# First gate product of a layer taken chunk by chunk behind the turned rows, with two zero matmuls in place of five

## The chip, the cores and the metric

One Trainium2 chip, all 8 cores, each with its own program and no traffic between cores. The metric is the device time of the slowest core in microseconds (us), as the median of several runs.

## What is computed

The reference is a macaron block on x of shape (4, 256, 256): half a transformer layer with a mixture of experts, gated linear attention, and the same half layer again with the same weights.

```python
x = x + 0.5 * ffn(layernorm(x))        # layer 0
x = x + gla(layernorm(x))
x = x + 0.5 * ffn(layernorm(x))        # layer 1

def ffn(x):
    h = rmsnorm(x, ln1_w)
    x = x + causal_attention(h) @ wo               # 16 heads of 128
    t = rmsnorm(x, ln2_w)
    cw = top6(softmax(t @ gate_w.T))               # 16 experts, 176 wide
    hh = silu(t @ eg_w[e].T) * (t @ eu_w[e].T)     # gate and up
    routed = sum_e cw[e] * hh @ ed_w[e].T
    shared = silu(t @ sg_w.T) * (t @ su_w.T) @ sd_w.T
    return x + routed + shared
```

## The kernel before

A core makes one tile of 128 rows of the output (half a sequence). Where attention needs the sequence's other rows, it computes those too: in layer 0 both tiles of a sequence (t = 0 the past, t = 1 its own), in layer 1 only its own tile. Work is in fp32 precision by splits: each operand is a rounded high part (fp32r) and the rest, its low part. A product is three passes: high rows by low weights, high rows by high weights, low rows by high weights. Rows of 256 elements are turned (transposed) into two chunks of 128 (DC = 2), so each pass is two matmuls.

The order on every engine is written by hand, and semaphores tie the engines together. What lies around the change, once in each layer (L = 0 and 1), between attention and experts:

- TensorE ends `project_out` (L1491), then VectorE (DVE) adds the residual in `rms_norm` (L1040, one instruction for each tile) into Y. TensorE meanwhile runs two matmuls on zeros (`keep_warm`, L1327, 128x512 in bf16, into a bank that nobody reads) and then turns each tile's two chunks with the identity (`transpose_z`, L1343). There are two tiles in layer 0 and one in layer 1.
- ScalarE (ACT) copies each turned chunk, scaled by the norm's weight, as the high part (`hT_high`, L586): each of its two instructions raises the semaphore `hT_hi` by 1. Then it makes the sum of squares (L731), from which GpSimd (POOL) makes the root (L519, L520) that the gate's tanh needs as its scale (semaphore `rms_scaled`).
- VectorE makes the low part of each chunk (`hT_low`, L886) once ScalarE has done both chunks of that tile. Each instruction raises `hT_ready` by 1.
- TensorE, after the turns, runs five more zero matmuls, and then `gate(L, 0)` and `up(L, 0)`. A unit is a pair of a group g of expert columns and a tile t. Group 0 is the shared expert, 352 columns wide; its up product is 368 wide, with the 16 router logits beside it. Units follow as `UNITS` lists them: in layer 0 these are (0,0), (0,1), (1,0), (6,0) and so on, 18 in all, in layer 1 nine. For each: gate, up, and later `transpose_hidden` (L1595) and `down` of earlier units.
- `gate` waits, for the first unit of each tile, through `wait_hT_high` until both chunks of the high part are there (hT_hi at 2 x (n + 1), n the tile's number among the norms). After the four passes on high rows it waits for both chunks of the low part (`rest`), and makes the last two.
- Of the weights, those of most groups are kept from layer 0 on (kept_h, kept_l). Groups 6, 7 and 8 pass through a ring (ring_h, ring_l): ScalarE rounds a piece (L597) and GpSimd subtracts to get its low part (L497), in the order of the planned schedule. The ring's sixth to eighth pieces that this touches are named 6d, 7g, 7u, and 8u: group and part (gate, up, down). ScalarE takes 6d up only after `hidden_high` of unit 1.

Of the kernel before, what the change touches and what calls it, by code (L numbers as in the profile page):

```python
# [27 lines left out]
P = 128  # L28
NB, S, D = 4, 256, 256
TILES, DC = S // P, D // P  # L30
# [7 lines left out]
WIDTHS = [2 * I] + [(2 if g in NARROW else 3) * P for g in range(1, 9)]  # L38
# [50 lines left out]
NORM_AT = {kt: n for n, kt in enumerate(NORMS)}  # L89
FFN_NORMS = (1, 4)  # L90
FIRST_OWN, PAST_NORM = (0, OWN), (3, 0)
Z_AT = {kt: n for n, kt in enumerate(kt for kt in NORMS if kt[0] not in FFN_NORMS and kt not in (FIRST_OWN, PAST_NORM))}
QUERY_TILES = (range(TILES), (OWN,))
# [104 lines left out]
def program(nc, x_in, front_in, att_in, gu_in, dn_in, mask_in, sums_in, out):  # L198
    ctx = ExitStack()
    with ctx:  # L200
# [3 lines left out]
        def sem(name):  # L204
            return ctx.enter_context(nc.semaphore(name))
# [15 lines left out]
        kept_h = sb("kept_h", KEPT_COLS, F32R)  # L221
        kept_l = sb("kept_l", KEPT_COLS, F32R)
        _, QKh, QKl = hl("QK", 2 * 512)

        with nc.sbuf_tensor("V", [P, 2 * 1024], F32R) as V:
# [41 lines left out]
        bank = [ctx.enter_context(nc.psum_tensor(f"bank{i}", [P, 512], F32)) for i in range(8)]  # L267

        def width(u):

            return WIDTHS[(UNITS[0] + UNITS[1])[u][0]]
# [3 lines left out]
        def gate_bank(u): return bank[u % 2][:, 0:width(u)]  # L275
# [51 lines left out]
        def landed(eng, n):  # L327
# [16 lines left out]
        z_ready, zT_done, hT_hi, hT_ready = sem("z_ready"), sem("zT_done"), sem("hT_hi"), sem("hT_ready")  # L344
# [10 lines left out]
        gate_done, up_done, tanh_ready, hid_ready = (  # L355
            sem("gate_done"), sem("up_done"), sem("tanh_ready"), sem("hid_ready"))
# [10 lines left out]
        def after(eng, sm, value):  # L367

            if value > 0:
                eng.wait_ge(sm, value)  # L370

        def unit(L, i):
            return UNIT_BASE[L] + i
# [903 lines left out]
        def _(pe):  # L1277
            def product(o, terms, start=True, stop=True, late=0, rest=None):


                hi = [((sh, ml), (sl, mh))[late] for (sh, sl), (mh, ml) in terms]
                hi += [(sh, mh) for (sh, sl), (mh, ml) in terms]
                lo = [((sl, mh), (sh, ml))[late] for (sh, sl), (mh, ml) in terms]
                for n, (a, b) in enumerate(hi + lo):
                    if rest and n == len(hi):
                        pe.wait_ge(*rest)
                    last = nc.tensor.matmul(o, a, b, start=start and n == 0,  # L1287
                                            stop=stop and n == len(hi + lo) - 1,
                                            skip_group_check=not (start and stop))
                return last  # L1290
# [21 lines left out]
            def hT(c, a, n):  # L1312
                return hTh[:, S * c + a:S * c + a + n], hTl[:, S * c + a:S * c + a + n]

            def part(pair, a, n):
                return pair[0][:, a:a + n], pair[1][:, a:a + n]

            def weights(*piece):

                pe.wait_ge(weight_ready, POSITION[piece] + 1)  # L1320
                return place(piece)

            def keep_warm(n, idle):


                for _ in range(n):
                    nc.tensor.matmul(idle[:, :], zeros[:, 0:P], zeros[:, :], start=True, stop=True)  # L1327

            def transpose_z(k, t):
                if k in FFN_NORMS:  # L1330
                    L = FFN_NORMS.index(k)
                    source = Y
                    pe.wait_ge(y_ready, TILES * L + QUERY_TILES[L].index(t) + 1)
                else:
                    source = Z
                    if (k, t) == FIRST_OWN:
                        pe.wait_ge(z_own_ready, 1)
                    elif (k, t) == PAST_NORM:
                        pe.wait_ge(z_past_ready, 1)
                    else:  # L1340
                        pe.wait_ge(z_ready, Z_AT[k, t] + 1)
                for c in range(DC):
                    last = nc.tensor.transpose(zT_bank(k, t)[:, P * c:P * c + P],  # L1343
                                               cols(source, t)[:, P * c:P * c + P], ident[:, :])
                last.then_inc(zT_done, 1)

            def wait_hT_high(k, t):

                n = DC * (NORM_AT[k, t] + 1)
                pe.wait_ge(hT_hi, n)  # L1350
                return hT_ready, n
# [25 lines left out]
            def attention(L):  # L1377
# [103 lines left out]
                def project_out(j):  # L1481
                    g = H * L + j
                    w = weights("att", L, "wo", j // 2)
                    pe.wait_ge(ctx_ready if L else ctx_hi, g + 1)
                    wh, wl = part(w, D * (j % 2), D)
                    passes = [(Ch, o, n) for n in range(len(tiles)) for o in (wl, wh)]
                    passes += [(Cl, wh, n) for n in range(len(tiles))]
                    for i, (c, o, n) in enumerate(passes):
                        if i == 2 * len(tiles) and L == 0:
                            pe.wait_ge(ctx_ready, g + 1)  # L1490
                        last = nc.tensor.matmul(cols(ao_bank, tiles[n]),  # L1491
                                                c[:, S * (g % 2) + P * n:S * (g % 2) + P * n + P], o,
                                                start=j == 0 and i == 0, stop=j == H - 1 and c is Cl,
                                                skip_group_check=True)
                    last.then_inc(wo_done, 1)
# [69 lines left out]
                for j in (H - 3, H - 2, H - 1):  # L1565
                    project_out(j)

            def gate(L, i):
                u = unit(L, i)
                g, t = UNITS[L][i]  # L1570
                rest = wait_hT_high(FFN_NORMS[L], t) if i < len(QUERY_TILES[L]) else None
                w = weights("moe", 0 if g in KEPT else L, g, 0)
                after(pe, hid_ready, u - 1)
                product(gate_bank(u), [(hT(c, P * t, P), part(w, WIDTHS[g] * c, WIDTHS[g])) for c in range(DC)],
                        rest=rest)\
                    .then_inc(gate_done, 1)

            def up(L, i):
# [102 lines left out]
            for L in range(2):  # L1681
                attention(L)
                tiles, k = QUERY_TILES[L], (1, 4)[L]
                keep_warm(2, bank[2])
                for t in tiles:
                    transpose_z(k, t)
                keep_warm(5, bank[2])
                gate(L, 0)
                up(L, 0)
                n = len(UNITS[L])  # L1690
                for i in range(1, n + 2):
                    past = i - PAST_ENDS if L == 0 else 0
                    if i < n:
                        gate(L, i)
                    if past == 5:
                        gla_sums()
                    if i < n:
                        up(L, i)
                    if past == 4:
                        gla_project(0)  # L1700
                    down_first = i == 2 and len(tiles) == 1
                    if down_first:
                        down(L, 0)
                    if i - 1 < n:
                        transpose_hidden(L, i - 1)
                    if i >= 2 and not down_first:
                        down(L, i - 2)
                    if past == 3:
                        transpose_z(2, 0)
                    if past == 7:  # L1710
                        gla_turn(0)
                    if past == 8:
                        gla_output(0)
                if L == 0:
                    keep_warm(4, bank[0])
                    transpose_z(2, 1)
                    keep_warm(3, bank[0])
                    gla_project(1)
                    gla_sum_own(0)
                    gla_sum_own(1)  # L1720
                    keep_warm(2, bank[4])
                    transpose_z(3, 0)
                    keep_warm(3, bank[7])
                    values(0, 0, range(0, 4))
                    gla_turn(1, (0,))
                    values(1, 0, range(0, 4))
                    gla_turn(1, (1,))
                    values(2, 0, range(0, 2))
                    gla_output(1)
                    values(2, 0, range(2, 4))  # L1730
                    values(0, 0, range(4, 6))
                    values(1, 0, range(4, 6))
                    values(2, 0, range(4, 6))
                    values(3, 0, range(0, 3))
                    transpose_z(3, 1)
                    values(3, 0, range(3, 6))
# [70 lines left out]
```

## Time and profile before

| | us |
|---|---|
| median of 3 runs | 252.08 |
| lowest and highest | 251.82, 252.11 |
| the profiled execution | 252.46 |
| its span on core 3, the slowest | 250.5 |
| spans of the 8 cores | 249.2 to 250.5 |
| mean granted TensorE clock, die 0 (cores 0 to 3) and die 1, as shares of 2.4 GHz | 0.989 and 0.999 |

TensorE (PE) is busy 97% of the span, PE's weight loads (PEld) 89%, VectorE 70%, ScalarE 63%, GpSimd 68%. A PE row's time runs from the start of its first matmul to the end of its last. Matmuls overlap, so the pace is read from the chain of waits, which lays them end to end. Times are from the start of the span.

### The profile page before, as it was taken

The page shows a single profiled execution, that of the slowest core. Times are in us where ns is not written, and L with a number is a line of the kernel's source. Part 1 is how long each engine was busy: PE and PEld are TensorE (multiplying, and loading weights), DVE is VectorE, ACT ScalarE, POOL GpSimd, SP SyncE. Part 2 cuts the span into 40 slices and gives each one's busy share as a digit, 9 for nine tenths or more (in the row PEclk, how much of TensorE's full clock was granted, in tenths as well). Part 3 has the DMA queues.
Part 4 walks back from the last instruction along what each step waited for, and adds up shares of the span by engine and source line. Part 5 has one row for each costly group of instructions (what it writes and reads, how often), then busy time and mean ns, then how long its engine had stood idle before and what let it go on. Part 6 is the DMA issues. An engine that isn't in the chain of part 4 may idle for free.

```text
span 250.5 us, 5318 instructions; the slowest of 8 cores (249.2 to 250.5 us)
## 1 busy us (share of the span) xinstructions
PE 242.7 (97%) x1749; PEld 224.0 (89%) x1749; DVE 174.8 (70%) x617; ACT 157.5 (63%) x399; POOL 169.7 (68%) x145
## 2 busy tenths in 40 slices
PE   8899999999999999999999999999989999999995
PEld 3689999999998799999999987788979997699994
DVE  2677778878777577455478987646798888476553
ACT  2579778787877378766445744366766775284551
POOL 1939798999996169999724874137778884176550
PEclk9998899999999999999999999999999999999999
DMA  6965558776456224788941372023544345024000
GB/s 148 302 194 148 165 130 237 150 189 184 116 182 183 71 64 129 193 210 248 218 120 44 106 175 58 0 50 108 143 129 128 92 136 171 20 61 130 0 1 21
DMA packets 15722, 32.27 MB, mean 129 GB/s; under 512 B 1744, under 2 KB 2384, under 8 KB 15696
## 3 DMA queue, kind: packets, MB, share of 16 engines
q1 hardware_dynamic: 15552, 31.74, 47.4%
q8 instruction: 14, 0.23, 0.4%
q10 hardware_dynamic: 144, 0.20, 0.3%
q14 instruction: 12, 0.10, 0.2%
HBM read 31.80 MB, written 0.13 MB: 127 GB/s over the span
## 4 chain that ended last, share of the span: by engine, by line
PE 84%; DVE 7%; ACT 3%; DMA 2%; issue 2%; POOL 1%; SPq 0%; ACTq 0%; DVEq 0%
PE bank L1287 47%; PE bank L1491 6%; PE bank L1366 5%; PE bank L1441 4%; PE bank L1430 4%; PE bank L1595 3%; DMA raw<-att_dram 2%; PE bank L1304 2%; PE bank L1458 2%; PE bank L1327 2%; PE bank L1618 2%; PE bank L1343 1%; PE bank L1298 1%; PE bank L1426 1%; DVE work L1069 1%
## 5 line engine op out<-in xcount | busy, mean ns | idle before, releaser
L497 POOL TENSOR_TENSOR ring_l<-raw,ring_h 128x512 fp32r<-128x512 f32 (+1 forms) x81 | 113.4, 1418 | 35.1 <-ACT ring_h L597 33.5
L597 ACT ACTIVATE ring_h<-raw 128x512 fp32r<-128x512 f32 (+1 forms) x71 | 47.9, 689 | 6.0 <-DMA raw<-att_dram 5.2
L1062 DVE SCALAR_TENSOR_TENSOR work<-work,bank 128x192 f32<-128x192 f32 (+2 forms) x54 | 15.7, 332 | 23.5 <-ACT work L740 23.5
L642 ACT ACTIVATE bank<-bank,nmax 128x256 f32<-128x256 f32 (+1 forms) x48 | 19.7, 410 | 19.5 <-DVE nmax L923 19.2
L497 POOL TENSOR_TENSOR kept_l<-raw,kept_h 128x768 fp32r<-128x768 f32 (+3 forms) x18 | 29.6, 1663 | 0.8
L1287 PE MATMUL bank<-kept_h,hT 128*128 128x384 f32 (+3 forms) x144 | 28.2, 317 | 0.0
L1287 PE MATMUL bank<-hT,ring_h 128*128 128x256 f32 x184 | 27.2, 285 | 0.0
L1287 PE MATMUL bank<-ring_h,hT 128*128 128x384 f32 (+1 forms) x136 | 26.0, 312 | 0.0
L923 DVE CUSTOM_DVE_ANT_0 bank<-bank,mask 128x256 f32<-128x256 f32 (+1 forms) x48 | 17.8, 398 | 10.1 <-PE bank L1430 9.7
L1287 PEld LDWEIGHTS bank<-hT,ring_h 128*128 128x128 f32 x184 | 24.4, 193 | 0.0
L1430 PE MATMUL bank<-QK 128*128 128x256 f32 x96 | 23.2, 324 | 0.4 <-DVE QK L913 0.3
L1287 PEld LDWEIGHTS bank<-kept_h,hT 128*128 128x128 f32 x144 | 23.5, 188 | 0.0
L740 ACT ACTIVATE work<-bank,half_rstd 128x384 f32<-128x384 f32 (+2 forms) x27 | 14.9, 553 | 12.7 <-PE bank L1287 11.7
L747 ACT ACTIVATE PT<-bank 128x384 fp32r<-128x384 f32 (+1 forms) x27 | 12.6, 467 | 15.5 <-PE bank L1595 15.4
L1287 PEld LDWEIGHTS bank<-ring_h,hT 128*128 128x128 f32 x136 | 21.7, 191 | 0.1
L905 DVE TENSOR_TENSOR QK<-bank,QK 128x384 fp32r<-128x384 f32 (+2 forms) x48 | 18.7, 417 | 3.4 <-ACT QK L627 3.3
L940 DVE TENSOR_SCALAR work<-bank,rinv 128x256 f32<-128x256 f32 (+1 forms) x48 | 19.6, 437 | 1.1
L1069 DVE SCALAR_TENSOR_TENSOR work<-bank,cw,work 128x176 f32<-128x176 f32 (+6 forms) x66 | 19.2, 342 | 0.3
L1287 PE MATMUL bank<-hT,ring_l 128*128 128x256 f32 x92 | 18.4, 285 | 0.0
L654 ACT ACTIVATE PT<-bank 128x256 f32<-128x256 f32 (+2 forms) x32 | 14.3, 447 | 5.9 <-PE bank L1441 5.6
L1287 PE MATMUL bank<-kept_l,hT 128*128 128x384 f32 (+3 forms) x72 | 17.5, 325 | 0.0
L627 ACT ACTIVATE QK<-bank 128x384 fp32r<-128x384 f32 x32 | 15.8, 494 | 2.3 <-PE bank L1287 0.8
(180 smaller groups left out, 600.6 us busy)
## 6 DMA issues: line engine op xcount, KB each, us to landing
raw<-att_dram SPq DMA_DIRECT2D x68, 256.0 KB, 3.6
raw<-gu_dram SPq DMA_DIRECT2D x18, 384.0 KB, 3.6
raw<-dn_dram SPq DMA_DIRECT2D x10, 384.0 KB, 3.6
raw<-gu_dram SPq DMA_DIRECT2D x4, 256.0 KB, 3.7
raw<-dn_dram SPq DMA_DIRECT2D x2, 256.0 KB, 4.2
raw<-gu_dram SPq DMA_DIRECT2D x1, 368.0 KB, 4.5
raw<-gu_dram SPq DMA_DIRECT2D x1, 352.0 KB, 4.9
front<-front_dram ACTq DMA_DIRECT2D x1, 194.0 KB, 3.7
```

The costliest lines, as they stand in the source:

```text
L497: nc.gpsimd.tensor_tensor(lo, raw_place(n), hi.bitcast(F32), ALU.subtract)\
L597: nc.scalar.activation(place(piece)[0], raw_place(n), ACT.Copy).then_inc(act_rounded, 1)
L627: nc.scalar.activation(QKh[:, 512 * (g % 2) + first:512 * (g % 2) + qkn], qk_bank(g)[:, first:qkn], ACT.Copy).then_inc(qk_hi, 1)
L642: last = nc.scalar.activation(score_bank(g)[:, a:b], score_bank(g)[:, a:b], ACT.Exp, bias=nmax[:, q:q + 1], scale=-1.0, accum_out=rsum[:, ...
L905: return v.tensor_tensor(QKl[:, a + o:a + o + n], qk_bank(g)[:, o:o + n], QKh[:, a + o:a + o + n].bitcast(F32), ALU.subtract)
L923: return v.tensor_tensor_reduce(out=score_bank(g)[:, a:b], in0=score_bank(g)[:, a:b], in1=added[:, a:b], scale=-SCALE, scalar=3.0e38, op0= ...
L940: last = v.tensor_scalar(probs[g % 2][:, a:b], score_bank(g)[:, a:b], rinv[:, q:q + 1], None, ALU.mult)
L1062: made = [wrote(v.scalar_tensor_tensor(tanh_t[u % 2][:, o], tanh_t[u % 2][:, o], 1.0, gate_bank(u)[:, o], ALU.add, ALU.mult)) for o in halves]
L1069: last = v.scalar_tensor_tensor(hid_t[u % 2][:, o], up_bank(u)[:, o], scale, tanh_t[u % 2][:, o], ALU.mult, ALU.mult)
L1287: last = nc.tensor.matmul(o, a, b, start=start and n == 0, stop=stop and n == len(hi + lo) - 1, skip_group_check=not (start and stop))
L1430: last = nc.tensor.matmul(score_bank(g)[:, P:P + S], part(qk, own, P)[q], part(qk, qn, S)[k], start=n == 0, stop=n == 2, skip_group_check= ...
L1491: last = nc.tensor.matmul(cols(ao_bank, tiles[n]), c[:, S * (g % 2) + P * n:S * (g % 2) + P * n + P], o, start=j == 0 and i == 0, stop=j = ...
```

## The change

Two edits, each of which acts once for each layer's junction from attention to experts.

First, the products on the first unit of each tile (two in layer 0, one in layer 1) go through a new function `first_gate`. It waits for the high part of chunk 0, makes its two passes (by low weights, by high weights), waits for chunk 1, makes its two, and then makes the two passes on low rows, each behind a wait for its own chunk. The six matmuls are the same; the order of the second and third is swapped. Second, the zero matmuls ahead of the first gate go from five to two.

```diff
--- before.py
+++ after.py
@@ -1565,14 +1565,30 @@
                 for j in (H - 3, H - 2, H - 1):
                     project_out(j)
 
+            def first_gate(u, k, t, w, n):
+
+                turned_at = DC * NORM_AT[k, t]
+                o, (high, low) = gate_bank(u), w
+                for c in range(DC):
+                    pe.wait_ge(hT_hi, turned_at + c + 1)
+                    for half in (low, high):
+                        nc.tensor.matmul(o, hT(c, P * t, P)[0], half[:, n * c:n * c + n],
+                                         start=c == 0 and half is low, stop=False, skip_group_check=True)
+                for c in range(DC):
+                    pe.wait_ge(hT_ready, turned_at + c + 1)
+                    last = nc.tensor.matmul(o, hT(c, P * t, P)[1], high[:, n * c:n * c + n],
+                                            start=False, stop=c == DC - 1, skip_group_check=True)
+                last.then_inc(gate_done, 1)
+
             def gate(L, i):
                 u = unit(L, i)
                 g, t = UNITS[L][i]
-                rest = wait_hT_high(FFN_NORMS[L], t) if i < len(QUERY_TILES[L]) else None
                 w = weights("moe", 0 if g in KEPT else L, g, 0)
                 after(pe, hid_ready, u - 1)
-                product(gate_bank(u), [(hT(c, P * t, P), part(w, WIDTHS[g] * c, WIDTHS[g])) for c in range(DC)],
-                        rest=rest)\
+                if i < len(QUERY_TILES[L]):
+                    first_gate(u, FFN_NORMS[L], t, w, WIDTHS[g])
+                    return
+                product(gate_bank(u), [(hT(c, P * t, P), part(w, WIDTHS[g] * c, WIDTHS[g])) for c in range(DC)])\
                     .then_inc(gate_done, 1)
 
             def up(L, i):
@@ -1684,7 +1700,7 @@
                 keep_warm(2, bank[2])
                 for t in tiles:
                     transpose_z(k, t)
-                keep_warm(5, bank[2])
+                keep_warm(2, bank[2])
                 gate(L, 0)
                 up(L, 0)
                 n = len(UNITS[L])
```

In layer 0 the rows on TensorE from the turns to the first up product read thus; a row names line, operation, out and in, shape, and how often it comes in a row.

```order
 L1343 MATMUL bank<-front,Y 128x128 x4
-L1327 MATMUL bank<-zeros 128x512 x5
-L1287 MATMUL bank<-kept_l,hT 128x352 x2
-L1287 MATMUL bank<-kept_h,hT 128x352 x4
+L1327 MATMUL bank<-zeros 128x512 x2
+L1575 MATMUL bank<-kept_l,hT 128x352
+L1575 MATMUL bank<-kept_h,hT 128x352
+L1575 MATMUL bank<-kept_l,hT 128x352
+L1575 MATMUL bank<-kept_h,hT 128x352
+L1579 MATMUL bank<-kept_h,hT 128x352 x2
```

Three zero matmuls are gone, and the six products of the first gate now alternate between low and high weights by chunk.

In layer 1 the same place with the semaphores that each row waits for, from the zeros to the last product of the first gate.

```order
-L1327 MATMUL bank<-zeros 128x512 x5
-L1287 MATMUL bank<-kept_l,hT 128x352 [waits hid_ready,weight_ready,hT_hi]
-L1287 MATMUL bank<-kept_l,hT 128x352
-L1287 MATMUL bank<-kept_h,hT 128x352 x2
-L1287 MATMUL bank<-kept_h,hT 128x352 [waits hT_ready]
-L1287 MATMUL bank<-kept_h,hT 128x352
+L1327 MATMUL bank<-zeros 128x512 x2
+L1575 MATMUL bank<-kept_l,hT 128x352 [waits hT_hi,hid_ready,weight_ready]
+L1575 MATMUL bank<-kept_h,hT 128x352
+L1575 MATMUL bank<-kept_l,hT 128x352 [waits hT_hi]
+L1575 MATMUL bank<-kept_h,hT 128x352
+L1579 MATMUL bank<-kept_h,hT 128x352 [waits hT_ready] x2
```

One wait for both high chunks became one for each chunk, and one wait for both low chunks became one for each of the last two products. On the other engines the instructions stand as they stood.

## Rows read from the trace of the kernel before

**Rows 1.** The chain of waits around layer 0's first gate: start, duration, what

```profile
84.12 0.43 DVE Y L1040
...
84.60 0.77 PE bank L1343 x4
85.37 1.08 PE bank L1327 x5
86.45 3.96 PE bank L1287 x24
```

**Rows 2.** The chain of waits around layer 1's first gate

```profile
216.79 0.44 PE bank L1343 x2
217.22 1.08 PE bank L1327 x5
218.30 4.09 PE bank L1287 x24
```

**Rows 3.** Timeline, layer 0: ScalarE's two high chunks, then VectorE's two low chunks

```profile
85.08 0.37 ACT L586 ACTIVATE hT<-bank,front 128x128 fp32r<-128x128 f32 x1 [2.09 <-PE bank L1343]
85.35 0.36 ACT L586 ACTIVATE hT<-bank,front 128x128 fp32r<-128x128 f32 x1
85.74 0.35 DVE L886 SCALAR_TENSOR_TENSOR hT<-bank,front,hT 128x128 fp32r<-128x128 f32 x1
86.01 0.34 DVE L886 SCALAR_TENSOR_TENSOR hT<-bank,front,hT 128x128 fp32r<-128x128 f32 x1
```

**Rows 4.** Timeline, layer 1: ScalarE's first chunk, both chunks; VectorE's two low chunks

```profile
217.26 0.37 ACT L586 ACTIVATE hT<-bank,front 128x128 fp32r<-128x128 f32 x1 [3.22 <-PE bank L1343]
217.26 0.63 ACT L586 ACTIVATE hT<-bank,front 128x128 fp32r<-128x128 f32 x2 [3.22 <-PE bank L1343]
217.92 0.35 DVE L886 SCALAR_TENSOR_TENSOR hT<-bank,front,hT 128x128 fp32r<-128x128 f32 x1 [0.73 <-ACT hT L586]
218.19 0.34 DVE L886 SCALAR_TENSOR_TENSOR hT<-bank,front,hT 128x128 fp32r<-128x128 f32 x1
```

**Rows 5.** Timeline of TensorE: a start behind a wait, then two in the stream

```profile
84.60 0.33 PE L1343 MATMUL bank<-front,Y 128*128 128x128 f32 x1
85.10 0.27 PE L1343 MATMUL bank<-front,Y 128*128 128x128 f32 x1
...
218.30 0.32 PE L1287 MATMUL bank<-kept_l,hT 128*128 128x352 f32 x1
```

**Rows 6.** Timeline of GpSimd and ScalarE: layer 0's root and tanh, then layer 1's

```profile
86.46 0.55 POOL L520 TENSOR_TENSOR half_rstd<-shifted,minus_half 128x1 f32<-128x1 f32 x1
87.51 0.56 ACT L740 ACTIVATE work<-bank,half_rstd 128x352 f32<-128x352 f32 x1 [0.50 <-PE bank L1287]
218.64 0.55 POOL L520 TENSOR_TENSOR half_rstd<-shifted,minus_half 128x1 f32<-128x1 f32 x1
219.36 0.56 ACT L740 ACTIVATE work<-bank,half_rstd 128x352 f32<-128x352 f32 x1 [1.07 <-POOL half_rstd L520]
```

**Rows 7.** Timeline of layer 0's ring: 6d rounded, POOL's burst, 8u, TensorE's up

```profile
93.59 0.84 ACT L597 ACTIVATE ring_h<-raw 128x768 fp32r<-128x768 f32 x1
94.51 5.48 POOL L497 TENSOR_TENSOR ring_l<-raw,ring_h 128x768 fp32r<-128x768 f32 x3 [1.81 <-ACT ring_h L597]
...
113.96 1.88 POOL L497 TENSOR_TENSOR ring_l<-raw,ring_h 128x768 fp32r<-128x768 f32 x1
116.09 0.51 PE L1287 MATMUL bank<-ring_l,hT 128*128 128x384 f32 x2
```

**Rows 8.** TensorE's waits, the longest of six: total us, times, longest

```profile
PE bank L1441 <- DVE work L940: 1.6, 2, 1.0
```

**Rows 9.** Stretches: length, busy by engine, then PE clock, DMA share, GB/s

```profile
18.00:31.00 13.00, 12.93 (x94) 12.48 (x93) 10.39 (x33) 10.88 (x32) 11.20 (x9) 0.81 0.58 157
87.50:150.00 62.50, 62.10 (x446) 60.53 (x444) 43.72 (x149) 40.24 (x79) 47.19 (x33) 1.00 0.57 149
```

**Rows 10.** The chain of waits on core 4, layer 0's turns

```profile
83.05 0.77 PE bank L1343 x4
```

## The prediction

> **What bounds the kernel now.** I read the page first: TensorE is busy 97% of the span, so the question is whether TensorE itself, at each of the two places that the change touches, does work that counts. Next the chain of waits, which lays the work that ended last end to end. At layer 0's junction it reads [rows 1]: VectorE's Y from 84.12, four turns from 84.60 (0.77), five zero matmuls from 85.37 (1.08, so 0.216 each), and from 86.45 the products of units 0 and 1, 24 matmuls in 3.96, so 0.165 each. At layer 1's it is the same with two turns [rows 2]: 216.79, zeros from 217.22 (1.08), products from 218.30 (4.09). In both places the zeros are on the chain. They do nothing for the result, and five of them are paid in full if what they cover has come earlier.
>
> What do they cover? The timeline of ScalarE and VectorE tells when the turned rows become usable. Layer 0, tile 0 [rows 3]: high part of chunk 0 from 85.08 to 85.45, of chunk 1 from 85.35 to 85.71; low part of chunk 0 from 85.74 to 86.09, of chunk 1 from 86.01 to 86.35. So by 86.35 everything is there, and the last product of the first gate begins only when the one before it streams past 87.1 or so: VectorE is 0.8 us ahead. Layer 1 [rows 4]: high part of chunk 0 until 217.63, of both until 217.89; low part of chunk 0 until 218.27, of chunk 1 until 218.53 (218.19 + 0.34). The first gate's six products follow each other from 218.30 to 219.27, so here the margin is much smaller, since with a single tile there are only two turns between Y and the zeros.
>
> **How I turn these into ends.** TensorE overlaps its matmuls, so I count ends. In a stream a 352-column product ends 0.16 after the one before (six in 0.97; 0.16 is 352 columns' share of the 0.165). A record of such a product is 0.32 long in the stream, and one of the 128-column turns 0.27, but 0.33 where it starts behind a wait [rows 5]; and that turn starts 0.05 after the end of the instruction that releases it (84.12 + 0.43 = 84.55, then 84.60) [rows 1, 5]. So a product of 352 columns that has to wait for time T ends at T + 0.05 + 0.06 + 0.32 = T + 0.43 at the earliest. That is an estimate from a turn, the nearest operation that starts behind a wait here.
>
> **Layer 0, part by part.** Removing three zeros: they end at 85.37 + 2 x 0.216 = 85.80 in place of 86.45, 0.65 earlier. The six products in the new order then end so. Chunk 0 by low weights: 85.80 + 0.16 = 85.96 (its rows allow 85.45 + 0.43 = 85.88, so no wait). By high weights 86.12. Chunk 1: 86.28 and 86.44 (allowed from 85.71 + 0.43 = 86.14). Low rows of chunk 0: 86.61 (allowed from 86.09 + 0.43 = 86.52). Low rows of chunk 1: 86.77 in the stream, allowed from 86.35 + 0.43 = 86.78. Before, the same product ended at 86.45 + 0.97 = 87.42. The gain is 87.42 - 86.78 = 0.64 us, just about the three zeros. The waits by chunk are not needed for it: with one wait for both high chunks the first product would be allowed from 86.14 and end 0.18 later than in this reckoning. So of the 0.64 about 0.2 hangs on the first edit, and the rest is the second's.
>
> **Layer 1.** The zeros end at 217.22 + 0.43 = 217.65. Chunk 0 by low weights: allowed from 217.63 + 0.43 = 218.06, later than the stream's 217.81, so TensorE stands still for 0.25. By high weights 218.22, then chunk 1 at 218.38 (allowed from 218.32) and 218.54. Low rows of chunk 0: 218.70 (allowed from 218.70). Low rows of chunk 1: allowed from 218.53 + 0.43 = 218.96, while the stream gives 218.86. Before it was 218.30 + 0.97 = 219.27. Gain 0.31 us; VectorE's second low chunk is the new bound, and since VectorE still waits for both of ScalarE's chunks, nothing in this change brings it forward. With two zeros kept, a third or fourth would have cost nothing here; the cover is gone and replaced by the true wait.
>
> **What the added waits cost.** Two of the products that did not wait before now do. Bound from below: nothing, as in the stream of 24 products [rows 1] three products carry waits that are already met, and the mean spacing is that of their columns. I exclude a gain from a wait. From above: 0.12 each (0.05 + 0.06, rounded up), as if each were a fresh start [rows 5], which makes 0.24 for each layer beyond what I count. I take nothing, as a met wait inside a stream is the nearer row, and keep 0.48 for the range. Swapping the second and third product changes no column count: nothing.
>
> A rule of the Trainium skill weighs on this. "TensorE: Matmul & The Clock Gate", in "Step-by-step: what each phase is for", says that the engine pulls a weight load ahead of matmuls in flight. A wait standing on that load would take the overlap away, and by this rule the price lies with waits that are not met, which here are two in layer 1. By the rule the sum is about the one I make, and by the upper bound it is half.
>
> **Does the gain survive behind the junction?** Three followers. First the tanh of unit 0. It needs the gate and GpSimd's root. Layer 0: the root ends at 86.46 + 0.55 = 87.01, the tanh started at 87.51, 0.09 after the gate's end [rows 6]. Now the gate ends at 86.78, so the root is last, and the tanh starts near 87.06: it gains 0.45, not 0.64. Layer 1: the root ends at 219.19, the tanh started at 219.36; it gains 0.11 of the 0.31. Both have slack, as the transposed hidden rows of unit 0 are wanted only after unit 1's up product, some 2 us later, and unit 1's tanh hangs on its own gate alone.
>
> Second, the ring in layer 0, which is the tightest place. GpSimd works without a break from 94.51 and finishes 8u at 113.96 + 1.88 = 115.84; TensorE wants 8u at 116.09 [rows 7]. Slack 0.25 us. If TensorE came 0.64 earlier and GpSimd did not, 0.39 would be lost. But GpSimd's burst waits 1.81 us for ScalarE's rounding of 6d at 93.59 [rows 7], which stands in ScalarE's order behind the hidden rows that TensorE turns after unit 2's up product. So the burst is timed by TensorE and moves with it.
>
> Third, everything later. In the list of TensorE's waits no row names GpSimd or a DMA, and the longest is 1.6 us in two [rows 8]; what stands behind those is work that TensorE released a moment before. A shift of the whole passes through.
>
> Sum: 0.64 + 0.31 = 0.95 us. The profiled execution took 252.46 for a span of 250.5, so it should become 251.5 with a span of about 249.55. It lies 0.38 above the median of 252.08, and I take the gain off the median: **251.1 us**.
>
> **Rivals.** (a) *The ring holds it.* GpSimd's burst is held by something else than TensorE, the slack of 0.25 is all that layer 0 keeps: 0.25 + 0.31 = 0.56, 251.5. For it: GpSimd has no gap for 20 us. Against: the 1.81 us before the burst [rows 7]. The upper price of the waits ends in the same place: 0.95 - 0.48 = 0.47, 251.6. (b) *Nothing arrives.* The zeros were not what TensorE really waited for, or a later pace that no row shows, such as weights landing, takes it all: 252.1. For it: the shift must pass through some 160 us of hand-ordered work on four engines. Against: [rows 8]. (c) *Slower by the clock.* Core 3 had a mean granted clock of 0.81 between 18 and 31 us [rows 9]; TensorE's levels are 1.2 and 2.4 GHz, and this mean lies between. Core 4, at full clock, stood at its turns at 83.05 [rows 10] where core 3 was at 84.60 [rows 1]: such a dip costs 1.55 us. If denser products in place of zeros bring one more on one die, right behind the junction, the time is 252.08 - 0.95 + 1.55 = 252.7. It decides from a dip that costs more than 0.95, that is three fifths of that one. Against: from 87.5 to 150 TensorE ran 446 products at 1.00 with 99% busy [rows 9], which is denser than anything that this change makes.
>
> The Trainium skill has a rule in favour of (c): the same page, in "Seeing it yourself", describes a limiter of peak current that takes a whole die to 13/16 of the clock when three cores run dense matmuls, and says that operands of zeros don't trip it. By that rule fewer zeros is a risk; the stretch at 1.00 speaks against it here, while the 0.81 of the earlier stretch is the very ratio.
>
> **How the numbers follow.** Forecast 0.63, at 251.1 with 250.95 to 251.3 around it. Rival (a) with the costs of waits 0.15, at 251.5 to 251.6. Rival (b) 0.12, at 252.1. Rival (c) 0.07, at 252.7. That all 1.30 us of the six removed zeros come through, since my start behind a wait is too dear: 0.03, at 250.8. A measurement of this kernel can tell some 0.2% (0.5 us) from no change, so faster means under 251.58: the forecast, the 0.03 and about two thirds of (a), 0.76; within 0.2%: the rest of (a) and (b), 0.17; slower 0.07. The range runs from 250.8 to 252.0, which leaves out (c) and the better half of (b).
>
> **What would show it.** In the chain the zeros become 0.43 in both places. The first gate's last product ends 1.4 us after the last turn in layer 0 (86.78 - 85.37) and 1.74 in layer 1 (218.96 - 217.22), where it was 2.05 in both. In layer 1 a product of `first_gate` shows idle time released by ScalarE's L586 and the last by VectorE's L886. The tanh of unit 0 is released by the root in both layers. From the turns to the end of the span core 3 takes 165.9 us now (250.5 - 84.60) and should take 164.95. If TensorE waits on GpSimd's L497 near 115 us, it is (a); if the clock drops behind either junction, (c); if the spans at the junctions shrink and the total doesn't, (b).

## The result, and the profile after

| | before | changed |
|---|---|---|
| median of 22 runs each, us | 251.84 | 251.08 |
| ratio, 95% interval | | 0.9974, 0.9966 to 0.9981 |
| spans of the 8 cores in the profiled execution | 249.2 to 250.5 | 248.2 to 249.0 |
| span from the first turn of layer 0 to VectorE's last instruction, median of 8 cores | 163.78 | 162.94 |

In 4 of the 69 executions of the kernel before on record here and in 5 of the 68 of the kernels with two zeros or fewer (the changed one, e1, e3, e5 to e10), one die or both showed a lower granted clock and the time was 16 to 25 us longer; the ratios leave these executions out (one of 22 on each side above, one of six of e3, three of six of e10).

The changed kernel is 0.26% faster: 0.65 us, between 0.48 and 0.86 by the interval (the ratio compares means; the medians lie 0.76 apart). The two profiled spans differ by more, 1.5 us, but 0.68 of that lies ahead of the change: core 3 began its turns at 84.60 [rows 1], where the slowest core of the changed kernel begins them at 83.92, without the stretch of lower clock of [rows 9] (between 18 and 31 us its granted clock is 1.00). That is why I use the last line of the table. It starts at the change itself, is nearly alike on all eight cores (163.75 to 163.85 before, 162.87 to 162.96 after), and leaves out some 2 us at the end for the output's transfer. On core 3 alone, from the turns to the end of the span, it was 165.9 and is 165.1 (248.8 - 83.68).

The chain of waits of the changed kernel around layer 0's first gate, on core 1 (start, duration, what), to be read beside [rows 1]:

```profile
83.92 0.77 PE bank L1343 x4
84.69 0.43 PE bank L1327 x2
85.12 0.67 PE bank L1575 x4
85.79 0.36 PE bank L1579 x2
86.15 1.01 PE bank L1287 x6
```

And around layer 1's, beside [rows 2]:

```profile
215.58 0.44 PE bank L1343 x2
216.01 0.43 PE bank L1327 x2
216.44 0.12 issue
216.56 0.88 PE bank L1575 x4
217.45 0.36 PE bank L1579 x2
217.81 3.12 PE bank L1287 x18
```

The zeros are down to 0.43 in both. In layer 0 the first gate ends 1.46 after the last turn (86.15 - 84.69), where it was 2.05. In layer 1 it ends 1.80 after (217.81 - 216.01), where it was 2.05, and a new piece has come in: TensorE stands empty for 0.12 behind the zeros, and the four products on high rows take 0.88 in place of 0.64. The timeline shows what it stands for. ScalarE's first chunk, VectorE's two low chunks and TensorE's weight loads in layer 1:

```profile
216.05 0.37 ACT L586 ACTIVATE hT<-bank,front 128x128 fp32r<-128x128 f32 x1 [3.21 <-PE bank L1343]
216.71 0.61 DVE L886 SCALAR_TENSOR_TENSOR hT<-bank,front,hT 128x128 fp32r<-128x128 f32 x2 [0.73 <-ACT hT L586]
216.53 0.19 PEld L1575 LDWEIGHTS bank<-kept_l,hT 128*128 128x128 f32 x1 [0.58 <-issue]
217.38 0.19 PEld L1579 LDWEIGHTS bank<-kept_h,hT 128*128 128x128 f32 x1
```

Chunk 0 is ready at 216.42, and its weight load (PEld) starts at 216.53. The second low chunk is ready at 217.32, and its load starts at 217.38. So both ends of the gate are tied to the true waits now. In layer 0 they are too: the first product's load starts at 84.88, again 0.11 after ScalarE's first chunk (84.40 + 0.37), and the four products on high rows take 0.67 in place of 0.64.

Behind the junctions, the root and the tanh of unit 0, and the ring's place for 8u:

```profile
85.78 0.55 POOL L520 TENSOR_TENSOR half_rstd<-shifted,minus_half 128x1 f32<-128x1 f32 x1
86.36 0.56 ACT L740 ACTIVATE work<-bank,half_rstd 128x352 f32<-128x352 f32 x1
93.22 3.67 POOL L497 TENSOR_TENSOR ring_l<-raw,ring_h 128x768 fp32r<-128x768 f32 x2 [1.78 <-ACT ring_h L597]
112.68 1.87 POOL L497 TENSOR_TENSOR ring_l<-raw,ring_h 128x768 fp32r<-128x768 f32 x1
114.84 0.51 PE L1287 MATMUL bank<-ring_l,hT 128*128 128x384 f32 x2
```

The tanh now starts 0.03 after the root's end, so it is the root that releases it. GpSimd's burst starts 9.30 after the turns (93.22 - 83.92), against 9.91 before (94.51 - 84.60): it moved with TensorE. 8u is done at 114.55, and TensorE takes it at 114.84. The slack is 0.29, where it was 0.25 [rows 7].

### The profile page after: what moved, and what is told of

The parts are those of the page before. It is cut to its first block, busy times and chain, and to the rows that moved or that the text cites. A ratio compares the mean times of both kernels' runs of the same rounds, so it can differ in the third digit from the quotient of the medians.

```text
span 249.0 us, 5306 instructions; the slowest of 8 cores (248.2 to 249.0 us)
## 1 busy us (share of the span) xinstructions
PE 240.5 (97%) x1743; PEld 221.5 (89%) x1743; DVE 174.7 (70%) x617; ACT 157.0 (63%) x399; POOL 169.6 (68%) x145
## 4 chain that ended last, share of the span: by engine, by line
PE 76%; DVE 11%; ACT 5%; POOL 3%; issue 2%; DMA 2%; DVEq 0%; ACTq 0%; POOLq 0%
PE bank L1287 42%; PE bank L1491 6%; PE bank L1366 5%; PE bank L1441 4%; PE bank L1430 3%; PE bank L1611 3%; PE bank L1458 2%; PE bank L1304 2%; POOL ring_l L497 2%; DMA front<-x_dram 2%; PE bank L1327 2%; PE bank L1634 2%; DVE bank L923 1%; ACT bank L642 1%; DVE QK L905 1%
## 5 line engine op out<-in xcount | busy, mean ns | idle before, releaser
L1287 PE MATMUL bank<-kept_h,hT 128*128 128x384 f32 (+2 forms) x132 | 25.8, 317 | 0.0
L1287 PEld LDWEIGHTS bank<-kept_h,hT 128*128 128x128 f32 x132 | 21.5, 188 | 0.0
L1441 PE MATMUL bank<-front,work 128*128 128x128 f32 x80 | 14.7, 282 | 1.7 <-DVE work L940 1.6
```

Source lines behind the costliest of these rows:

```text
L1287: last = nc.tensor.matmul(o, a, b, start=start and n == 0, stop=stop and n == len(hi + lo) - 1, skip_group_check=not (start and stop))
L1441: last = nc.tensor.transpose(turned[:, P * n:P * n + P], probs[g % 2][:, first + P * n:first + P * n + P], ident[:, :])
```

## The experiments

All of them are read by the same three numbers, each a median over the 8 cores of the profiled execution: from the start of the first turn to the start of the first up product (the first row of 128x368) in either layer, and from layer 0's first turn to VectorE's last instruction. The gate's end is 0.17 later than the start of the first up product. Each ratio is to executions of the kernel before that ran in the same series. The diff of e1 is to the kernel before, those of e2 to e6 and of e9 are to the changed kernel, and those of e7, e8 and e10 to the kernel that the text names; "..." stands where a diff is shortened.

| kernel | layer 0 | layer 1 | first turn to end | ratio to before, 95% |
|---|---|---|---|---|
| before | 2.65 | 2.32 | 163.78 | |
| changed | 2.06 | 2.07 | 162.94 | 0.9974, 0.9966 to 0.9981 |
| e1 zeros only | 2.23 | 2.23 | 163.29 | 0.9987, 0.9978 to 0.9995 |
| e2 chunks only | 2.65 | 2.32 | 163.77 | 1.0005, 0.9996 to 1.0014 |
| e3 no zeros | 2.07 | 2.06 | 162.92 | 0.9979, 0.9960 to 0.9998 |
| e4 eight zeros | 3.30 | 2.97 | 165.09 | 1.0076, 1.0044 to 1.0107 |
| e5 waits ahead | 2.06 | 2.07 | 162.97 | 0.9986, 0.9974 to 0.9998 |
| e6 split banks | 2.03 | 2.03 | 162.89 | 0.9963, 0.9951 to 0.9976 |
| e7 split signals | 2.00 | 1.93 | 162.75 | 0.9959, 0.9947 to 0.9972 |
| e8 combined | 1.86 | 1.86 | 162.54 | 0.9948, 0.9935 to 0.9960 |
| e9 wait order | 2.06 | 2.07 | 162.93 | one execution, no ratio |
| e10 combined, order | 1.86 | 1.86 | 162.49 | 0.9939, 0.9921 to 0.9958 |

### e1: the zeros alone

```diff
-                keep_warm(5, bank[2])
+                keep_warm(2, bank[2])
```

> Two zeros in place of five, the first gate as before (one wait for both high chunks). My theory: the first gate is now timed by ScalarE's second high chunk, 1.11 us after the start of the turns in layer 0 and 1.10 in layer 1; a product that waits ends 0.54 later, and five more follow at 0.16. From the first turn's start to the gate's end: 2.46 us in layer 0 (2.82 before, 2.23 with the whole change) and 2.45 in layer 1 (2.48 before, 2.23 with the whole change). So about 0.4 us of gain, and the chunk waits bring the other half. Rival (the zeros are all of it, chunk waits bring nothing): 2.23 in both, 0.84 of gain.

Measured: 2.40 us to the gate's end in both layers (2.23 + 0.17), 0.49 of gain from the first turn to the end. The rival falls. The timeline in layer 1, on core 7, shows the one wait for both high chunks:

```profile
216.29 0.44 PE L1343 MATMUL bank<-front,Y 128*128 128x128 f32 x2
216.57 0.59 PE L1327 MATMUL bank<-zeros 128*128 128x512 bf16 x2
216.77 0.63 ACT L586 ACTIVATE hT<-bank,front 128x128 fp32r<-128x128 f32 x2 [3.21 <-PE bank L1343]
217.45 0.19 PEld L1287 LDWEIGHTS bank<-kept_l,hT 128*128 128x128 f32 x1 [0.78 <-ACT hT L586]
217.45 0.58 PE L1287 MATMUL bank<-kept_l,hT 128*128 128x352 f32 x2 [0.28 <-ACT hT L586]
```

Both chunks are ready at 217.40, and the load starts 0.05 later. The gate is 0.05 faster than I expected, since a start behind this wait costs less than in the changed kernel, where the load starts 0.11 later. The source shows a difference: in the kernel before and in e1 `wait_hT_high` comes first in `gate`, so the open wait is written ahead of those on the weights and on hid_ready; `first_gate` writes it behind them. (The rows with semaphores in the section on the change list them the other way round, the last written first.) So the change also moved a wait, which I had not seen; e5 and e9 tell what that does. The zeros bring 0.49, the chunks the other 0.35, but only once the zeros are gone.

### e2: the chunks alone

```diff
-                keep_warm(2, bank[2])
+                keep_warm(5, bank[2])
```

> The first gate chunk by chunk, with five zeros as before. My theory: every wait is met behind five zeros, so the stretch from the first turn to the gate's end stays at 2.82 us in layer 0 and 2.48 in layer 1, and the time is that of before within 0.1 us. Rival (each added wait costs 0.12 although met): 3.06 and 2.72, some 0.5 us slower than before.

Measured: 163.77 against 163.78, and the two stretches are those of before. Layer 0's chain on core 1:

```profile
84.98 1.08 PE bank L1327 x5
86.06 0.64 PE bank L1575 x4
86.70 0.32 PE bank L1579 x2
87.02 1.01 PE bank L1287 x6
```

Six products in 0.96 with four waits on turned rows among them, against 0.97 with two. Here a wait that is met costs TensorE nothing, nor does the swap of the second and third product. The upper bound of 0.12 for each met wait is gone.

### e3: no zeros at all

```diff
-                keep_warm(2, bank[2])
```

> The whole change, with no zeros at all between turns and first gate. My theory: the true waits bound both places already, so the stretches stay at 2.23 us in both layers and the time is that of the changed kernel. Rival (the remaining zeros still cost): 0.43 us less in each layer. Rival (fewer zeros bring a lower granted clock behind the junction): the mean clock of some cores below 0.99 in the stretch behind 84 or 216 us, and a longer span.

Measured: 2.07 and 2.06, 162.92: nothing more to be had from zeros. The last two are hidden. The chain in layer 1, core 1:

```profile
215.56 0.45 PE bank L1343 x2
216.01 0.02 issue
216.04 0.38 ACT hT L586
216.41 0.14 issue
216.55 0.88 PE bank L1575 x4
217.43 0.36 PE bank L1579 x2
```

ScalarE's chunk stands where the zeros stood. As for the clock, the stretch behind layer 1's turns, on core 1 of this kernel (length, busy time of PE, PEld, DVE, ACT, POOL with counts, granted clock, DMA share, GB/s):

```profile
216.00:249.00 33.00, 29.67 (x208) 29.00 (x208) 18.43 (x65) 16.62 (x32) 17.09 (x11) 0.99 0.14 40
247.00:249.00 2.00, 0.00 (x0) 0.00 (x0) 0.00 (x0) 0.00 (x0) 0.00 (x0) 0.90 0.19 66
```

What is missing from 1.00 lies behind 247, where TensorE has nothing left to do. From 84 to 244 the granted clock is 1.00, the level of 2.4 GHz, on all eight cores, in this kernel as in the changed one.

### e4: eight zeros

```diff
-                keep_warm(2, bank[2])
+                keep_warm(8, bank[2])
```

> The whole change, with eight zeros in each place. My theory: TensorE's time there passes through to the end one to one: the stretches are 3.47 us in layer 0 and 3.13 in layer 1, and the span from the first turn to the end is 1.3 us longer than before (163.78 to 165.08 us). Rival (a slack behind the junctions takes up part of it, or GpSimd's ring sets the pace): clearly less than 1.3 us, with the missing part in the stretch between the junctions.

Measured: 3.47 and 3.14 to the gate's end, 165.09 to the end, 1.31 more than before for six more zeros of 0.216, which are 1.30. That two edits separate it from the kernel before does no harm, since e2 shows that the chunk waits add nothing behind five zeros. Nothing behind the junctions takes up a part. Both directions pass one to one: e1's stretches lost 0.42 and 0.09, and 0.49 arrived.

### e5 and e9: when a product starts behind a wait

The changed kernel starts its weight load 0.11 after ScalarE's chunk, and 0.06 after VectorE's. Two runs ask what makes the difference. e5 moves the waits that were met long ago ahead of the zeros:

```diff
-                w = weights("moe", 0 if g in KEPT else L, g, 0)
-                after(pe, hid_ready, u - 1)
+                w = place(("moe", 0, g, 0)) if i == 0 else weights("moe", 0 if g in KEPT else L, g, 0)
+                if i:
+                    after(pe, hid_ready, u - 1)
...
+                weights("moe", 0, 0, 0)
+                after(pe, hid_ready, unit(L, 0) - 1)
                 keep_warm(2, bank[2])
```

> The whole change, with the waits on the weights and on hid_ready moved from the first gate's first product to the zeros ahead of it, so that this product waits for hT_hi alone. In the changed kernel its weight load starts 0.11 us after ScalarE's chunk is done in layer 1, while the last product, with one wait, starts its load 0.06 after VectorE's. Theory 1 (more than one wait on an instruction costs 0.05): the load now starts 0.06 after ScalarE's chunk. Theory 2 (the late start belongs to the release by ScalarE or to TensorE standing empty): still 0.11. By both the gate's end stays, since VectorE's second low chunk bounds it: first turn to first up product 2.06 us in both layers, and the time is that of the changed kernel within 0.1 us.

e9 keeps all three on the product and only writes the open one first:

```diff
-                    pe.wait_ge(hT_hi, turned_at + c + 1)
+                    if c:
+                        pe.wait_ge(hT_hi, turned_at + c + 1)
...
+                if i < len(QUERY_TILES[L]):
+                    pe.wait_ge(hT_hi, DC * NORM_AT[FFN_NORMS[L], t] + 1)
                 w = weights("moe", 0 if g in KEPT else L, g, 0)
                 after(pe, hid_ready, u - 1)
```

> The whole change with the same waits on the first gate's first product, written in another order: hT_hi, which is the one still open, first, and the weights and hid_ready, met long before, behind it. In the changed kernel the open wait is written last and the weight load starts 0.11 after ScalarE's first chunk is done in layer 1; with the open wait alone it starts 0.05 after. Theory 1 (the order decides, an open wait written behind others costs 0.06): 0.05. Theory 2 (the number of waits decides): 0.11. The stretches stay at 2.06 and the time within 0.1 us of the changed kernel by both.

The release and the load, e5 on core 7:

```profile
216.33 0.37 ACT L586 ACTIVATE hT<-bank,front 128x128 fp32r<-128x128 f32 x1 [3.21 <-PE bank L1343]
216.75 0.19 PEld L1575 LDWEIGHTS bank<-kept_l,hT 128*128 128x128 f32 x1 [0.52 <-ACT hT L586]
```

and e9 on core 2, the chain and the load:

```profile
215.87 0.43 PE bank L1327 x2
216.30 0.03 issue
216.33 0.91 PE bank L1576 x4
```

```profile
215.91 0.37 ACT L586 ACTIVATE hT<-bank,front 128x128 fp32r<-128x128 f32 x1 [3.22 <-PE bank L1343]
216.33 0.19 PEld L1576 LDWEIGHTS bank<-kept_l,hT 128*128 128x128 f32 x1 [0.52 <-ACT hT L586]
```

In e5 the load starts 0.05 after the chunk (216.70). So the late start belongs neither to the release by ScalarE nor to TensorE standing empty; whether the number of waits makes it or their order, e5 can't tell. In e9 the chunk is ready at 216.28, and the load follows by 0.05 too. The number of waits is that of the changed kernel, so the order decides, and the explanation by number falls. All eight cores agree, in both layers: from the start of ScalarE's first chunk to the start of the load it is 0.48 to 0.49 in the changed kernel, and 0.41 to 0.42 in e5 and in e9. The stretches stay at 2.06 and 2.07 in both, as expected. The runs give e5 less than its profile does, 0.9986 against 162.97 of 163.78: three of its seven executions took 251.9 to 252.1, each with one core at 250.1 to 250.3 and the others under 249.9, and they left no trace.

### e6, e7 and e8: past the next bounds

In the kernels so far both turned chunks lie in one PSUM bank, and VectorE waits for both of ScalarE's reads before its own. The Trainium skill ("PSUM — Partial Sum Buffer", "PSUM bank collisions raise a hardware error") says that two engines must not access one bank in the same partitions at once, even if both read; no run here tries it. e6 gives the two chunks of the first turned tile banks of their own, so that VectorE follows chunk by chunk, and moves one update of X behind:

```diff
+        def zT(k, t, c):
+            if c and (k, t) in ((1, 0), (4, OWN)):
+                return bank[6 if k == 1 else 5][:, P * c:P * c + P]
+            return zT_bank(k, t)[:, P * c:P * c + P]
...
-                    nc.scalar.activation(hT_view(hTh, c, t), zT_bank(k, t)[:, P * c:P * c + P], ACT.Copy,
+                    nc.scalar.activation(hT_view(hTh, c, t), zT(k, t, c), ACT.Copy,
...
-                dve.wait_ge(hT_hi, DC * (n + 1))
+                split = (k, t) in ((1, 0), (4, OWN))
                 for c in range(DC):
+                    dve.wait_ge(hT_hi, DC * n + (c + 1 if split else DC))
...
                     v.scalar_tensor_tensor(cols(X, t), cols(Y, t), 0.5, cols(X, t), ALU.mult, ALU.add)\
                         .then_inc(x_half, 1)
-                for t in tiles:
                     hT_low(FFN_NORMS[L], t)
```

> The whole change, and the two chunks of the first turned tile in banks of their own, so that VectorE makes the low part of chunk 0 while ScalarE still makes the high part of chunk 1; in layer 0 VectorE's update of X for the second tile moves behind the first tile's low chunks. Theory (VectorE's second low chunk is the bound): it ends some 0.25 us earlier, and the next bound, the first product's start behind ScalarE's first chunk plus five products, or in layer 0 the two zeros, lets through 0.04 to 0.06 in each layer: 2.00 and 2.02 us from the first turn to the first up product, 0.1 us in all below the changed kernel. Rival (VectorE is no bound): 2.06 in both.

e7 adds to e6 a signal from TensorE for each turned chunk:

```diff
-                act.wait_ge(zT_done, n + 1)
+                split = (k, t) in ((1, 0), (4, OWN))
                 for c in range(DC):
+                    act.wait_ge(zT_done, DC * n + (c + 1 if split else DC))
...
-                last.then_inc(zT_done, 1)
+                    last.then_inc(zT_done, 1)
```

> As the run with split banks, and TensorE signals each turned chunk of the tile by itself, so that ScalarE starts on chunk 0 0.10 us earlier. Theory: layer 1 is bound by ScalarE's first chunk and gains 0.10 more (1.92 us from the first turn to the first up product); layer 0 is bound by the two zeros behind the second tile's turns and stays at 2.00. In all 0.2 us below the changed kernel. Rival (each signal and wait costs what it gives): no gain over the run with split banks.

e8 adds to e7 the edit of e5, and leaves one zero:

```diff
-                keep_warm(2, bank[2])
+                keep_warm(1, bank[2])
```

> All of it together with one zero in place of two: split banks, a signal for each chunk, the other waits ahead of the zeros. Theory: both layers are bound by ScalarE's first chunk: 0.75 + 0.49 + 0.81 = 2.05 us from the first turn to the gate's end, 1.88 to the first up product in both layers, 0.36 us below the changed kernel in all, a span of 162.58 us from the first turn to the end (163.78 before, 162.94 changed). Rival (something behind the junction takes what is gained here, such as GpSimd's ring with its 0.25 us of slack): the same two stretches, and the rest of the span longer.

Measured: 2.03 and 2.03, then 2.00 and 1.93, then 1.86 and 1.86, e8 0.02 better than reckoned. In e6 VectorE starts its low chunks in layer 1 0.40 after ScalarE's first chunk starts (216.62 and 216.22 on core 2), against 0.66 in [rows 4]: it did come 0.26 earlier, and the gate hardly noticed. From the first turn to the end e6 gains 0.05 on the changed kernel (half of what I expected, as the gate was bound by two things that lay 0.04 apart), e7 0.19, e8 0.40. e8's chain in layer 1, core 4:

```profile
215.39 0.34 PE bank L1348
215.73 0.02 issue
215.75 0.38 ACT hT L591
216.13 0.04 issue
216.18 0.91 PE bank L1580 x4
217.08 0.33 PE bank L1584 x2
```

One turn, one chunk on ScalarE, then six products: no zero and no piece of VectorE is left in between. Of the 0.41 that the two stretches lost against the changed kernel, 0.40 arrive at the end, so the ring holds nothing back here either.

### e10: the order of waits in another place

In `project_out` too a wait that is still open is written behind one that is met. e10 is e8 with these two swapped:

```diff
-                    w = weights("att", L, "wo", j // 2)
                     pe.wait_ge(ctx_ready if L else ctx_hi, g + 1)
+                    w = weights("att", L, "wo", j // 2)
```

> The combined version, and in project_out the wait for the context is written ahead of the wait for the weights. In the changed kernel and in the combined one the last project_out of layer 1 starts its weight load 0.12 after VectorE's L958 is done. Theory 1 (order decides): 0.06, and the span from the first turn to the end is 162.48 or a little less (162.54 combined). Theory 2 (number decides): 0.12 and 162.54.

The chain of the changed kernel, core 1, ahead of the last `project_out`, and then that of e10, core 6:

```profile
214.03 0.30 DVE Cl L958
214.34 0.14 issue
214.47 0.60 PE bank L1491 x3
```

```profile
213.57 0.30 DVE Cl L964
213.87 0.04 issue
213.92 0.63 PE bank L1496 x3
```

The empty piece is 0.14 on all eight cores of the changed kernel and of e8, and 0.04 on all eight of e10; the product's record grew by 0.03. From the first turn to the end it is 162.49 against 162.54 in e8. The order decides here too. The gain of 0.05 in the profile is too small for the runs to tell from e8, and e10's ratio rests on three executions. Against before, e10 and e8 both beat the changed kernel: 0.61% and 0.52% against 0.26%.

## Why the prediction was right, and where it was off

**The zeros on the chain.** Right: 0.43 in both layers, and e4 shows that a zero there costs its 0.216 in full until it is hidden. I reckoned 0.65 of it paid in layer 0 and less in layer 1.

**The size of one term: where it was off.** Layer 0, 0.64 forecast, 0.59 measured (the stretch from turn to up product, 2.65 to 2.06). Layer 1, 0.31 forecast, 0.26 measured (31.56 to 31.30 us from its first turn to the end). Both are off by the same term, the start behind a wait. I took T + 0.43 for the end of a product of 352 columns whose release comes at T, and worked it out from a turn. It measured 217.81 - 217.32 = 0.49 behind VectorE's low chunk, and 0.54 behind ScalarE's high chunk in layer 1 (216.56 + 0.40 - 216.42). The turn was the wrong neighbour in two ways that account for these sizes: its weight load is 0.14 us and not 0.19, and its only wait has no other ahead of it, where the first product's open wait is written last (0.05 more, e5 and e9). In layer 0 this term decided both ends of the gate, though I had one of them free and the other tied. I took the first product to follow the zeros at 85.96, with 85.88 allowed; with 0.54 in place of 0.43 it is allowed at 85.99, and so it starts 0.03 late. The last product was at 86.77 in the stream and 86.78 by the wait: a tie, that the dearer wait decided.

**VectorE's second low chunk is the bound.** Right for the changed kernel in both layers: e3 shows that the zeros are no bound, and e6 that this chunk is, as moving it brings the gate forward. But the first product's start lies right behind it: with the low chunk moved (e6), only 0.03 came free in layer 0 and 0.04 in layer 1.

**About 0.2 us of layer 0 hang on the chunk waits.** Right: e1 lacks 0.17 there. What I did not say is that in layer 1 the chunk waits carry most of it: 0.16 of 0.25.

**How the waits would look in the trace.** The sign that I gave for layer 1 did not come as written. In the changed kernel the trace puts the 0.58 of idle time of the weight load down to "issue" and not to L586, and shows none before the last load; that these two wait for ScalarE and VectorE is read from the times, 0.11 and 0.06 behind the chunks. In e5 and e9 that idle time, 0.52, carries the name of L586.

**Met waits cost nothing.** Right; e2 has 163.77 against 163.78. The rule of the Trainium skill on weight loads that are pulled ahead of matmuls in flight ("TensorE: Matmul & The Clock Gate", "Step-by-step: what each phase is for") agrees with e2: each of the four waits of the first gate stands ahead of a product, and the six still follow each other at 0.16.

**The gain survives.** Right. The two stretches lost 0.59 and 0.25, and 0.84 arrived at VectorE's last instruction. From the first up product of layer 0 to the first turn of layer 1 it is 129.56 before and 129.57 after, from layer 1's first up product to the end 29.24 in both (medians of the eight cores). That puts rival (a), the ring, and rival (b), nothing arrives, out, with GpSimd's burst that moved and with e8, where 0.40 of a further 0.41 arrive; e4 shows the same for a delay. That the tanh in both layers gained less than the gate did no harm, as said.

**Rival (c), the clock.** Not seen: from 84 to 244 us the granted clock is 1.00 on all cores in the profiled executions of the changed kernel, of e3, which has no zeros at all, and of e8, with one. One execution of the changed kernel (252.32) had a core at a mean clock of 0.992 that took some 2 us longer than the others, and one of e3 and one of e4, with eight zeros, had a core at 0.993; they left no trace, so where the clock fell is open. I also priced the dip too high, at 1.55 from core 3 against core 4: cores whose clock was 1.00 between 18 and 31 us begin their turns up to 0.74 apart too (83.18 to 83.92 in the changed kernel). The median of die 0 is 84.31 with the dip and 83.56 without, which makes some 0.75, an estimate from two executions; at that price one more dip would not have made the kernel slower. The Trainium skill ("TensorE: Matmul & The Clock Gate", "Seeing it yourself") describes a limiter that takes a die to 13/16 of the clock. The stretch at 0.81 in [rows 9] has that ratio, so these runs do not disprove it; it only did not come behind either junction.

**The sum.** 0.95 forecast, 0.84 in the profile, 0.65 in the runs with an interval that ends at 0.86. The first gap is the start behind a wait, the step that was mis-sized: 0.43 reckoned, 0.49 and 0.54 measured. The second I can't split further: the runs time the slowest of eight cores, and the cores reach the first turn at times from 83.05 to 84.60 before and 83.18 to 83.92 after, which mixes noise from ahead of the change into each time.

## What to carry to other kernels

Dummy matmuls ahead of a real product cost their full time here as soon as they ended after the operands were there (e1, e4), and nothing before that (e3): lay the end of the last dummy beside the end of what it covers, for each place by itself, and remove as many as lie behind. Taking a wait apart by chunks gives nothing while something else still covers it (e2) and nearly half of the gain once that is gone; do both edits or expect half. After such a cut look for the next bound at once, since here three bounds lay close together (in layer 0 the first up product starts 2.06 us after the first turn in the changed kernel, 2.03 with VectorE's chunk moved, 2.00 with ScalarE's moved too), and only moving all of them, zeros included, brought another 0.4 us.

## What the runs showed of the hardware that was not expected

In the two places tried, an instruction of TensorE that has several waits started later when the one that was open was written last. With `hT_hi` behind the met waits on the weights the load began 0.11 us after the release; written first, or alone, 0.05 (e9, e5, on all cores and in both layers). At `project_out` swapping two waits took the empty time in the chain from 0.14 to 0.04 (e10). What makes this was not looked into.

The end of a product of 352 columns whose wait has just been met lies 0.48 to 0.49 us behind the release with its open wait alone or first, and 0.54 with it last, where the same product in the stream ends 0.16 after the one before. From the start of its weight load to its end it is 0.43 in both cases (217.38 to 217.81, 216.53 to 216.96). That the load and the product's own latency (its record is 0.32 long even in the stream [rows 5]) are laid bare for each open wait is my reading of these rows; the profile models the ends of matmuls, and no run takes the two apart.
